# Attention with a gated expert layer on eight cores: the row of maxima in two transfers, and new orders of the pairs of heads

### Which function is being tuned?

```python
xn = layernorm(x)                              # x: 2048 tokens x 128
q, k, v = heads(xn @ Wq), heads(xn @ Wk), heads(xn @ Wv)   # 16 heads of 64
scores = q @ k.T + position_bias               # bias by bucketed distance
s = (softmax(scores) @ v).merged() @ Wo
# experts: 8 of 128 -> 512 -> 128, the top 2 of each token
gates = softmax(top_k(xn @ Wr + br, 2))
h = relu(xn @ W1[e] + b1[e]); y = h @ W2[e] + b2[e]
out = x + s * silu(sum_e gates[e] * y[e])      # float32
```

### What was edited?

The row of maxima reaches `MR` by one transfer for each head, 2 in place of 4 for a pair, each taking the two columns of `nm` that belong to the two query tiles; in `MR` the two tiles' values then lie alternately, and the last product of `scores` reads them with a step of two elements. The order of the key blocks changes from 2, 0, 1, 3, 7, ... to 1, 7, 2, 3, 0, ..., so that the near bias is added in steps 0, 1 and 4 instead of 1, 2 and 4, the largest (own block) in step 4 instead of step 1. The jobs of a pair get new steps; the first pair has lists of its own, into which the last pieces of the expert layer go. The second bank pair for the experts' first layer is `DB[1]` instead of `CT`, and the experts' second layer accumulates in `CT`.

```diff
--- before.py
+++ after.py
@@ -30,7 +30,7 @@
 STEPS = NT // 2
 NSTEP = NPAIR * STEPS
 
-KEY_ORDER = [2, 0, 1, 3, 7, 4, 5, 6]
+KEY_ORDER = [1, 7, 2, 3, 0, 4, 5, 6]
 NEAR_STEPS = [KEY_ORDER.index(block) for block in (0, 1, STEPS - 1)]
 OWN, NEXT, PREV = NEAR_STEPS
 
@@ -83,7 +83,7 @@
 TENSOR_ORDER = jobs(
     "xq.0 warm.0 u.0 warm.1 warm.2 u.1 a.0 a.1 up.0 warm.3 route.0 x.0 q.0 up.1 down.0 a.2 a.3 x.1 x.2 k.0 q.1 up.2 "
     "b.0 k.1 x.3 up.3 k.2 k.3 m.0 down.1 m.1 b.1 m.2 down.2 m.3 m.4 m.5 up.4 m.6 down.3 m.7 up.5 m.8 down.4 gt.0 "
-    "m.9 m.10 q.2 m.11 down.5 m.12 m.13 q.3 m.14 up.6 m.15 k.4 k.5 up.7 down.6")
+    "m.9 m.10 q.2 m.11 down.5 m.12 m.13 q.3 m.14 up.6 m.15 k.4 k.5 down.6 up.7")
 SCALAR_ORDER = jobs(
     "own.0 w.0 xq.0 u.0 u.1 stats.0 stats.1 a.0 norm.0 w.1 hidden.0 a.1 padded.0 x.0 q.0 exp.0 a.2 w.2 a.3 x.1 w.3 "
     "x.2 k.0 q.1 hidden.1 b.0 b.1 k.1 xh.0 x.3 k.2 w.4 k.3 w.5 hidden.2 b.2 b.3 hidden.3 hidden.4 hidden.5 w.6 gt.0 "
@@ -92,7 +92,7 @@
     "own.0 stats.0 xq.0 stats.1 scale.0 a_low.0 scale.1 norm.3 a_low.1 shift.0 x_low.0 q_low.0 compare.0 a_low.2 "
     "a_low.3 lift.0 x_low.1 x_low.2 k_low.0 pick.0 q_low.1 k_low.1 x_low.3 sum.0 k_low.2 m_max.0 k_low.3 m_max.1 "
     "sum.1 m_max.2 m_max.3 sum.2 m_max.4 m_max.5 sum.3 m_max.6 m_max.7 m_max.8 sum.4 m_max.9 q_low.2 m_max.10 "
-    "m_max.11 m_max.12 m_max.13 sum.5 q_low.3 m_max.14 m_max.15 combine.0 xh_low.3 k_low.4 k_low.5 sum.6 xh_low.2")
+    "m_max.11 m_max.12 m_max.13 sum.5 q_low.3 m_max.14 m_max.15 combine.0 xh_low.3 k_low.4 k_low.5 xh_low.2")
 POOL_ORDER = jobs(
     "w_low.0 marks.0 w_low.1 norm.1 norm.2 w_low.2 v.0 w_low.3 w_low.4 w_low.5 w_low.6 w_low.7 xh_low.0 xh_low.1")
 SCALAR_LOADS = jobs(
@@ -102,8 +102,8 @@
     "w1.5 w2.3 w2.4 w1.6 w2.5 w1.7 w2.6 tables.1 tables.2 w2.7 row.0")
 
 TENSOR_STEPS = [[jobs(slot) for slot in step.split("|")] for step in (
-    "max.0||", "max.1|keys_first.1|keys_second.1", "|max.2|", "max.3||",
-    "max.4 out_first.0|out_second.0|max.5", "|max.6|max.7", "||", "keys_first.0|keys_second.0|")]
+    "||max.0", "max.1|keys_first.1|keys_second.1 max.2", "||max.3 max.4", "||max.5",
+    "|out_first.0 out_second.0|", "|max.6|max.7", "||", "keys_first.0||keys_second.0")]
 SCALAR_STEPS = [jobs(step) for step in (
     "exp.0 high.0", "exp.0 high.0 k_high.1", "exp.0 ctx.0 high.0", "exp.0 high.0",
     "exp.0 high.0", "exp.0 high.0", "exp.0 high.0", "exp.0 high.0")]
@@ -111,14 +111,20 @@
     "k_high.0", "", "", "",
     "", "", "", "")]
 VECTOR_STEPS = [jobs(step) for step in (
-    "k_low.0", "max.0 near.0", "max.1 near.0", "k_low.1 ctx.0",
-    "max.2 max.3 near.0 max.4 heads.0", "heads.1 max.5 max.6 max.7", "combine.0", "")]
-
-TENSOR_EARLY = [jobs(step) for step in ("down.7 bias2.0", "", "")]
-SCALAR_EARLY = [jobs(step) for step in ("", "", "")]
-VECTOR_EARLY = [jobs(step) for step in ("sum.7 sum_bias.0", "", "")]
-
-SHARES = [job for job in TENSOR_ORDER + sum(TENSOR_EARLY, []) if job[0] in ("down", "bias2")]
+    "near.0", "k_low.0 max.0 near.0", "max.1 max.2 k_low.1", "ctx.0 max.3 max.4",
+    "near.0", "max.5 heads.0 heads.1 max.6", "max.7 combine.0", "")]
+
+FIRST_TENSOR_STEPS = [[jobs(slot) for slot in step.split("|")] for step in (
+    "max.0||down.7", "keys_first.1|max.1|keys_second.1 bias2.0", "max.2|max.3|", "max.4||",
+    "max.5 max.6||", "|max.7|", "keys_first.0||", "keys_second.0||")]
+FIRST_SCALAR_STEPS = [jobs(step) for step in (
+    "exp.0 high.0", "exp.0 k_high.1 high.0", "exp.0 high.0", "exp.0 high.0",
+    "exp.0 high.0", "exp.0 high.0", "exp.0 high.0", "exp.0 high.0")]
+FIRST_VECTOR_STEPS = [jobs(step) for step in (
+    "sum.6 near.0", "max.0 sum.7 near.0 max.1", "sum_bias.0 k_low.1 max.2", "",
+    "max.3 max.4 near.0", "max.5 max.6 max.7 combine.0", "", "")]
+
+SHARES = [job for job in TENSOR_ORDER + [job for step in FIRST_TENSOR_STEPS for slot in step for job in slot] if job[0] in ("down", "bias2")]
 
 def small_jobs(order):
 
@@ -140,7 +146,7 @@
     return g > 0
 
 
-TWO_BANK_JOBS = [(kind, i, g) for g in range(NPAIR) for slots in TENSOR_STEPS for slot in slots for kind, i in slot
+TWO_BANK_JOBS = [(kind, i, g) for g in range(NPAIR) for slots in (TENSOR_STEPS if g else FIRST_TENSOR_STEPS) for slot in slots for kind, i in slot
                  if kind in ("max", "keys_first", "out_first") and exists(kind, i, g)]
 
 
@@ -160,9 +166,9 @@
         ST, CT = ps("ST", 2 * CH), ps("CT", 2 * CH)
         DB = [ps("DB0", 2 * CH), ps("DB1", 2 * CH)]
 
-        UP = [ST, CT]
-        YB = DB[1][:, CH:2 * CH]
-        SMALL_BANKS = [DB[0][:, 0:CH], DB[0][:, CH:2 * CH], DB[1][:, 0:CH]]
+        UP = [ST, DB[1]]
+        YB = CT[:, CH:2 * CH]
+        SMALL_BANKS = [DB[0][:, 0:CH], DB[0][:, CH:2 * CH], CT[:, 0:CH]]
 
         share = lambda *job: SHARES.index(job)
         bank_of = lambda *job: SMALL_BANKS[SMALL.index(job) % 3]
@@ -203,6 +209,7 @@
         y, ey = t_("y", [P, QT, D]), t_("ey", [P, QT, D])
 
         mx, mxb, nm = t_("mx", [P, 2, QT, STEPS]), t_("mxb", [P, 2, QT, STEPS]), t_("nm", [P, 2 * QT], F32R)
+
 
         MR, LIFT = t_("MR", [P, 2, NQ], F32R), t_("LIFT", [P, STEPS, NPAIR], F32R)
         far_h, far_l, marks = t_("far_h", [P, STEPS, H], F32R), t_("far_l", [P, STEPS, H]), t_("marks", [P, 3])
@@ -324,9 +331,7 @@
 
                     sp.wait_ge(nm_ready, g + 1)
                     for h in range(2):
-                        for t in range(QT):
-                            sp.dma_start(raw(MR[h * DK + ONE:h * DK + ONE + 1, g % 2, t * P:(t + 1) * P]),
-                                         raw(nm[:, h * QT + t:h * QT + t + 1])).then_inc(row_in, 16)
+                        sp.dma_start(raw(MR[h * DK + ONE:h * DK + ONE + 1, g % 2, :]), raw(nm[:, h * QT:(h + 1) * QT])).then_inc(row_in, 16)
 
                 def load_first_tables(p):
                     if p == 0:
@@ -600,10 +605,10 @@
                                 nc.tensor.matmul(ST[:, r * CH + i * NQ:r * CH + (i + 1) * NQ], keys[lane(r), tile], qs[lane(r), g, :],
                                                  start=k == i == 0, stop=False, skip_group_check=True)
                     if s == 0:
-                        pe.wait_ge(row_in, 16 * 2 * QT * (g + 1))
+                        pe.wait_ge(row_in, 16 * 2 * (g + 1))
                     for r in range(2):
                         nc.tensor.matmul(ST[:, r * CH:(r + 1) * CH], LIFT[lane(r), s, g:g + 1].to_broadcast([DK, P]),
-                                         MR[lane(r), g % 2, :].unsqueeze(1).to_broadcast([DK, 2, NQ]),
+                                         MR[lane(r), g % 2, :].rearrange("k (p t) -> k t p", t=QT).unsqueeze(1).to_broadcast([DK, 2, QT, P]),
                                          start=False, stop=True, skip_group_check=True).then_inc(st_ready[r], 1)
 
                 def values(n, i):
@@ -615,7 +620,7 @@
                             if g:
                                 pe.wait_ge(ctx_saved, g)
                             else:
-                                pe.wait_ge(h_ready, E * NJ)
+                                pe.wait_ge(y_read, len(SHARES))
                                 pe.wait_ge(xparts, NC)
                                 pe.wait_ge(ones_ready, 2)
                         wait_low_parts(pe, n)
@@ -633,7 +638,7 @@
 
                     k = TWO_BANK_JOBS.index(job)
                     if k == 1:
-                        pe.wait_ge(y_read, len(SHARES))
+                        pe.wait_ge(h_ready, E * NJ)
                     if k >= 2:
                         kind, i, g = TWO_BANK_JOBS[k - 2]
                         if kind == "max":
@@ -704,15 +709,14 @@
                 pe.wait_ge(gT_saved, 1)
                 for n in range(NSTEP + LAG):
                     g, s = divmod(n, STEPS)
-                    slots = TENSOR_STEPS[s] if n < NSTEP else [[], [], []]
+                    slots = (TENSOR_STEPS if g else FIRST_TENSOR_STEPS)[s] if n < NSTEP else [[], [], []]
                     if n < NSTEP:
                         scores(n)
-                    if n < LAG:
-                        for kind, i in TENSOR_EARLY[n]:
-                            setup[kind](i)
                     for i in range(3):
                         for kind, j in slots[i]:
-                            if exists(kind, j, g):
+                            if kind in setup:
+                                setup[kind](j)
+                            elif exists(kind, j, g):
                                 work[kind](j, g)
                         if i < 2 and n >= LAG:
                             values(n - LAG, i)
@@ -866,17 +870,16 @@
                     for kind, i in FIRST_OF_STEP[s]:
                         if g and exists(kind, i, g - 1):
                             high_keys(i, g - 1)
-                    for kind, i in SCALAR_STEPS[s]:
+                    for kind, i in (SCALAR_STEPS if g else FIRST_SCALAR_STEPS)[s]:
                         if kind == "exp":
                             exponentials(n)
```

(18 more changed lines are left out.)

### What does the profiler show before the change?

How to read it: one execution, slowest core, us unless ns; L and a number is a source line. 1 busy time by engine, 2 the same in 40 slices (tenths; PEclk the granted TensorE clock), 3 DMA queues, 4 the chain that set the end, 5 groups by cost and what they waited for, 6 DMA issues and landing times.

```text
span 288.8 us, 6258 instructions; the slowest of 8 cores (282.7 to 288.8 us)
## 1 busy us (share of the span) xinstructions
PE 254.3 (88%) x2422; PEld 205.8 (71%) x2422; DVE 198.8 (69%) x377; ACT 186.9 (65%) x234; POOL 178.6 (62%) x157
## 2 busy tenths in 40 slices
PE   0787689998679899989999999999899999978992
PEld 0166578977558687868887788888778787855872
DVE  3386456789488568937967794787679579905584
ACT  2248468546277768767785967777596678658750
POOL 1408703005349948867887689688768968874551
PEclk9999979999999999999999999999999999999998
DMA  5868602560003000300300030021000000000000
GB/s 105 213 172 221 236 2 74 129 179 3 0 1 82 4 0 7 75 3 2 78 5 0 2 83 0 2 54 28 4 0 2 1 2 5 0 3 0 2 0 18
DMA packets 17549, 13.00 MB, mean 45 GB/s; under 512 B 10040, under 2 KB 14912, under 8 KB 17520
## 3 DMA queue, kind: packets, MB, share of 16 engines
q1 hardware_dynamic: 16752, 12.44, 17.6%
q10 hardware_dynamic: 768, 0.16, 0.3%
HBM read 12.38 MB, written 0.20 MB: 44 GB/s over the span
## 4 chain that ended last, share of the span: by engine, by line
PE 44%; DVE 26%; DMA 12%; SPq 7%; issue 5%; ACT 4%; ACTq 0%; DVEq 0%
PE CT L626 15%; DVE mx L1086 9%; PE ST L600 9%; DMA MR<-nm 6%; SPq L328 5%; DVE mxb L1095 4%; PE ST L605 4%; DMA W<-in_w 4%; DVE acc L1153 3%; PE DB L672 3%; PE DB L549 3%; PE DB L655 3%; DMA ident<-in_ident 2%; ACT PR L844 2%; PE DB L442 1%
## 5 line engine op out<-in xcount | busy, mean ns | idle before, releaser
L413 POOL TENSOR_TENSOR PL<-PR,PH 128x512 fp32r<-128x512 f32 x120 | 153.4, 1304 | 57.7 <-ACT PH L851 57.2
L844 ACT ACTIVATE PR<-ST 128x1024 f32<-128x1024 f32 x64 | 65.7, 1026 | 53.8 <-PE ST L605 29.7
L851 ACT ACTIVATE PH<-PR 128x1024 fp32r<-128x1024 f32 x64 | 67.8, 1060 | 6.3 <-PE CT L626 0.4
L1086 DVE TENSOR_REDUCE mx<-DB 128x4 f32<-128x1024 f32 x56 | 67.3, 1221 | 1.8 <-PE DB L655 0.7
L626 PE MATMUL CT<-PH,xh 64*128 64x512 f32 x256 | 52.6, 405 | 0.6 <-DVE PL L1173 0.6
L626 PE MATMUL CT<-PH,xl 64*128 64x512 f32 x256 | 50.6, 389 | 0.0
L626 PE MATMUL CT<-PL,xh 64*128 64x512 f32 x256 | 50.4, 388 | 0.0
L600 PE MATMUL ST<-Qh,K 64*128 64x256 f32 x384 | 40.2, 286 | 3.8 <-ACT PR L844 2.8
L600 PEld LDWEIGHTS ST<-Qh,K 64*128 64x128 f32 x384 | 31.5, 184 | 12.3 <-ACT PR L844 8.8
L382 POOL TENSOR_TENSOR W1S<-W,W1S 128x512 fp32r<-128x512 f32 x8 | 10.2, 1276 | 41.9 <-ACT W1S L789 41.8
L605 PE MATMUL ST<-MR,LIFT 64*128 64x512 f32 x128 | 26.0, 402 | 7.1 <-DMA MR<-nm 7.1
(11 more groups left out here) (160 smaller groups left out, 417.8 us busy)
## 6 DMA issues: line engine op xcount, KB each, us to landing
W<-in_w SPq DMA_DIRECT2D x16, 256.0 KB, 4.9
tab<-bias_by_distance SPq DMA_DIRECT2D x8, 384.0 KB, 3.4
edge<-bias_by_distance SPq DMA_DIRECT2D x16, 90.0 KB, 3.5
xe<-in_x SPq DMA_DIRECT2D x2, 512.0 KB, 11.0
PR<-in_wqT SPq DMA_DIRECT2D x1, 512.0 KB, 13.3
PR<-in_wvT SPq DMA_DIRECT2D x1, 512.0 KB, 9.1
PR<-in_wkT SPq DMA_DIRECT2D x1, 512.0 KB, 9.2
PR<-in_wo SPq DMA_DIRECT2D x1, 512.0 KB, 11.0
```

What stands on the lines that cost most here:

```text
L413: nc.gpsimd.tensor_tensor(PL[:, n % RS, :, h, :], PR[:, n % RP, :, h, :], raw(PH[:, n % RS, :, h, :]), ALU.subtract).then_inc(lo_done, 1)
L844: nc.scalar.activation(PR[:, n % RP, :, :, :].rearrange("p i h q -> p h i q"), ST[:, :].rearrange("p (h i q) -> p h i q", i=2, h=2), ACT.E ...
L851: nc.scalar.activation(PH[:, n % RS, :, :, :], PR[:, n % RP, :, :, :], ACT.Copy).then_inc(hi_done, 1)
L1086: nc.vector.reduce_max(mx[:, :, t, 2 * c:2 * c + 2], place_of("max", j, g)[:, :].rearrange("p (h s k) -> p h s k", h=2, s=2), AX).then_inc ...
```

### How fast was the old version?

| | before |
|---|---|
| timed runs | 303.12 us median of 3 (293.65 to 303.94) |
| the profiled execution's own time | 290.65 us |
| its span, slowest core (cores 282.7 to 288.8) | 288.8 us |
| TensorE matmul busy | 254.3 us, 88% |
| VectorE, ScalarE, GpSimd busy | 198.8, 186.9, 178.6 us |
| granted TensorE clock, slowest core | 0.99 |
| TensorE busy in 125 to 151 us and in 204 to 230 us, each about one pair | 24.56 and 25.20 of 26 us |
| matmuls of L605 that waited for the row, whole span | 7.1 us in 8 waits |
| transfers of the row (L328) | 32, a median of 2.1 us to landing |

### What did the forecast say?

TensorE was taken as the bound, idling mainly for the row; 6.5 + 1 = 7.5 us less gave about 283 us profiled (from 290.65) and 286.5 timed (from 293.65). Predicted 287 us, range 282 to 297.

### Faster or slower?

The edit cost 1.1% of the run time.

| | before | after |
|---|---|---|
| median of 18 runs (lowest to highest) | 300.68 us (290.71 to 309.17) | 295.53 us (293.81 to 297.9) |
| ratio of after to before | | 1.0112, 95% interval 1.008 to 1.0145 |
| profiled execution's own time, span of its slowest core | 290.65, 288.8 us | 296.42, 294.4 us |
| TensorE matmul busy | 254.3 us (88%) | 269.0 us (91%) |
| waits of TensorE's matmul for the row | 7.1 us in 8 | none |

In some executions the cores of a die had a granted clock of about 0.82 to 0.90 in place of 0.99 and took longer; every ratio in this document leaves them out (2 of 6 executions remain for the old order with two transfers, 4 or more for every other kernel), while the median of before in the table holds them. So the kernel became slower by 1.1%, about 3 us, though its row arrives earlier.

A forecast was written before the change was run, and what follows sets the result against it.

The forecast's parts named there:

- products and bytes as unchanged: Whole kernel: products and bytes stay the same, with no term for them in the sum.
- The rival: Stepped read of MR in `scores`' last product doubles its 0.23 us: 15 us more, about 301 us; over 2% slower 0.09.
- TensorE sets the pace: Eight pairs of heads: TensorE busy 24.56 to 25.20 of 26 us, idling nearly all for the row, 7.1 us.
- Two transfers in place of four: Row's path in each pair: two issues fewer, 1.26 us, of which 0.8 us a pair is saved, 6.5 us in all.
- The new order is about even: Steps of a pair: about 0.4 us lost at step 0's edge addition, 0.42 us pause after step 2's gone; counted even.
- the first pair's own lists: First pair: large addition leaves step 1, last expert work spreads over two steps; estimated gain 1 us.
- a pause of 0.42 us: Behind step 2's edge addition in most pairs, 3.6 us in 11 waits; claimed to go with the new order.

### Why was the prediction wrong?

**The main cause.** The change made the kernel slower because the last product of `scores` now reads the row `MR` with a step of two float32 elements. That read took each of its 128 matmuls from 402 to 613 ns, 13.7 us of busy time on TensorE, in a stage where TensorE is busy 25.80 of 26 us. With everything else of the change kept and only the step of the read taken out (the maxima then reach the wrong queries, but the amount of work is the same), the kernel took 283.33 us, 0.9697 of before; with the step it took 295.53 us, 1.0112 of before. The step costs 12 us, the rest of the change wins 9, and 3 remain as loss. The old order of keys and jobs, given nothing but the two transfers and the stepped read, took 1.0084 of before (1.0043 to 1.0126), so the new order is not needed for the loss. Four contiguous runs of 128 elements took 392 ns, like the contiguous read, so short runs are not the reason; whether the third level of the stepped pattern has a part beside the step, no run tells.

**The failed step.** The prediction counted products and bytes as unchanged and gave the read with a step a price of zero in its sum. The number of products did not change, but the time of one did. The diff has this read in plain sight, and the prediction even named it as the strongest way to a slower kernel, at 0.23 us in each of 64 steps. That price was right: a product follows the last one of `scores` after 0.44 us in place of 0.23. What was wrong is the weight, 0.09 for slower by over 2% and nothing in the sum, for something about which no row of before, where all reads of this product are contiguous, could tell. Where the profile has no row of the new form, the two prices belong beside each other with weights that say so.

**The rival's time.** The prediction put the slow case at about 301 us, from 286.5 plus 15. It came to 295.53 us. Without the step the kernel is at 283 and not at 286.5, and of the 14 us of longer products 12 reached the end. That 295.53 us lies inside the stated range of 282 to 297 us is luck: the sum behind that range forecast 7.5 us less than before, and the range was drawn wide for the spread of the timed runs and not for this cost.

**TensorE sets the pace, and nearly all that it idles is the wait for the row.** Right. The matmuls waited 7.1 us for the row before; with two transfers alone the wait fell to 0.9 us and the time to 0.9717 of before.

**Two transfers in place of four are worth 6.5 us.** Right in kind and a little small: alone, in the old order, they took off 8.3 us (0.0283 of 292; 7.1 to 9.5 by the interval), in the new order with the plain read about 10 us (1.0032 to 0.9697). Two issues of 0.59 us and their gaps, 1.26 us a pair or 10 us in all, are the whole time taken off the row's path. The wait itself fell by only 6.2 us in the old order (7.1 to 0.9), and what gave the other 2 us stays open.

**But a saving holds only while its wait exists.** With the stepped read in place, four transfers gave 1.0113 and two gave 1.0084 of before, with intervals that overlap (1.0087 to 1.014 and 1.0043 to 1.0126). The longer products had already eaten the wait, from 7.1 to 0.8 us, so earlier arrival bought next to nothing. Seen the other way, the step cost only 3.3 us where it could fill that wait, and where the wait was gone it cost 10.7 us in the old order (0.9717 to 1.0084) and 12 us in the new one. The two parts of the change meet in the same idle time: the 8.3 us that one wins and the 3.3 us that the other costs alone do not add to the measured result.

**The new order is about even, and the first pair's own lists win 1 us.** Even holds; the 1 us is not shown. With two transfers and the plain read the old order took 0.9717 of before and the new one 0.9697; with the stepped read 1.0084 and 1.0112; with four transfers the new order took 1.0032 (0.9986 to 1.0078). These differences are 0.6 us faster and twice 0.8 to 0.9 us slower, all inside the intervals. How the balance was made up was in part wrong: the prediction let a pause of 0.42 us behind the edge addition of most pairs go, in which TensorE's weight loads wait for ScalarE's exponential. Between 125 and 257 us there were 11 such waits before, 3.6 us in all; after the change there were 16, with 4.4 us.

**A rule by which the step would be free.** The Trainium skill, page "SBUF — State Buffer", section "Door 1: The DMA port swizzle", says that consecutive accesses to the same line of 16 bytes run at full bandwidth if at least two fall on each line, and that float32 can so be strided by up to four elements for free. By that rule the read of this row, at a step of two, would be free, and the kernel would take the 283 us that it took with the plain read. Here the measurement differs: the same matmul took 392 ns with the plain read and 613 ns with the stepped one, so for this read of TensorE the measurement decides.

### What carries over to other kernels?

When a layout is changed to save transfers, look at who reads it, and how often: the row was written once for a pair and read in eight steps, and the saving of 1.26 us of issuing was paid for by 0.21 us in each of the eight reads of the engine that sets the pace. Before a saved wait is added to a sum, check that no other part of the same change fills it. And an access form that the trace has no row of is worth a measurement by itself: changed alone in the finished kernel, this one expression gave 4%.

### What did the runs show of the hardware?

A float32r matmul of 64 rows by 512 columns, two of them side by side, took 392 ns with its moving operand contiguous in SBUF, and 612 ns (607 to 630) with a step of two elements; the next one started 0.44 us behind it in place of 0.23. Splitting the contiguous read into four runs of 128 elements changed nothing (392 ns). Larger steps, and a pattern of three levels without a step, were not tried. The transfer of 128 partitions to one row took 2.0 us to landing with two elements from each partition and 2.1 us with one, so the second element cost no time that shows; what two more transfers cost was their issue, 0.59 us each.
